# An attention layer and routed experts in one kernel: the order of VectorE's chains in routing, and what runs between routing and the experts

## The edit

The roots are worked out beside the statistics, ahead of VectorE's first read of the logits; the choice follows by itself, with the low parts of one expert's weights in eight of the passes; the slots follow the choice, beside the normalisation. The aggregation of the statistics is replaced by operations on all eight graphs at once, and the two weights of a token come from one reciprocal of 1 + exp(gap) and 1 + exp(-gap). The counts are carried in `base` and not in `taken`. GpSimd writes the ids, and the last scatter stands in the first block. The zero rows of the second list are written during the first expert tiles. TensorE's second product of the attention moves to the end of its own pass. The core of the diff:

```diff
+        def zero_tail(sp, l, e):
+            rows, width = ((firsts_dram, R1), (seconds_dram, R2))[l]
+            base = (e - l) * CAP
+            row = sp.value_load(tails[0:1, l, e:e + 1], min_val=base, max_val=base + TOKENS)
+            sp.dma_start(rows[bass.ds(row, TILE), :].rearrange("(c p) r -> p c r", p=P),
+                         zeros[:, :, 0:width]).then_inc(tails_zero[l], 16)
...
             def act_gap(act, j):
                 act.wait_ge(gap_ok, j + 1)
-                nc.scalar.activation(egap[:], gap[:], ACT.Exp).then_inc(egap_ok, 1)
+                for l, sign_of in enumerate((1.0, -1.0)):
+                    last = nc.scalar.activation(egap[:, :, l], gap[:], ACT.Exp, scale=sign_of)
+                last.then_inc(egap_ok, 1)
...
+            def dve_roots(dve, one, two, r):
+                chain = Chain(dve, root_step)
+                n = slice(0 if one is not None else 1, 2 if two is not None else 1)
+                m = slice(n.start, 3 if two is not None else 1)
+                if one is not None:
+                    dve.wait_ge(moment1_step, one + 1)
+                if two is not None:
+                    dve.wait_ge(moment2_step, 1)
+                even, odd = bn[r][:, n, :, 1], bn[r][:, n, :, 4]
+                chain.mark(nc.vector.tensor_tensor(apart[:, n, :], even, odd, ALU.subtract))
+                yield True
+                nc.vector.tensor_tensor(mean[r][:, n, :], even, odd, ALU.add)
+                yield True
+                chain.mark(nc.vector.tensor_tensor(within2[:, n, :], bn[r][:, n, :, 2], bn[r][:, n, :, 5], ALU.add))
+                chain.mark(nc.vector.scalar_tensor_tensor(apart[:, n, :], apart[:, n, :], 0.25, apart[:, n, :],
+                                                          ALU.mult, ALU.mult))
+                yield True
+                chain.follow()
+                chain.mark(nc.vector.scalar_tensor_tensor(vari[:, n, :], within2[:, n, :], 1.0 / D, apart[:, n, :],
+                                                          ALU.mult, ALU.add))
+                yield True
+                chain.follow()
+                if two is not None:
+                    nc.vector.tensor_scalar(var[:, 2, :], vari[:, 1, :], 1.0 + EPS, EPS * EPS, ALU.mult, ALU.add)
+                chain.mark(nc.vector.tensor_scalar(var[:, n, :], vari[:, n, :], EPS, None, ALU.add))
+                yield True
+                chain.follow()
+                if one is not None and one >= 2:
+                    dve.wait_ge(xn_ok, 2 * one - 2)
+                if two is not None and two >= 2:
+                    dve.wait_ge(xh2_ok, two - 1)
+                chain.mark(nc.vector.tensor_scalar(seed[:, m, :].bitcast(I32), var[:, m, :].bitcast(I32),
+                                                   -0.5, ROOT_SEED, ALU.mult, ALU.add))
+                yield True
+                src, dst = seed, root[r]
...
+                chain.mark(nc.vector.tensor_tensor(lower[:], picks[:, 0, :], picks[:, 1, :], ALU.is_gt))
+                yield True
...
+                yield True
+                chain.mark(nc.vector.tensor_scalar(sign[:], lower[:], 2.0, -1.0, ALU.mult, ALU.add))
+                yield True
+                chain.follow()
+                if j >= 1:
+                    dve.wait_ge(egap_ok, j)
+                nc.vector.tensor_tensor(gap[:], gap[:], sign[:], ALU.mult).then_inc(gap_ok, 1)
...
             def dve_place(dve, j):
                 r = j % NS
                 chain = Chain(dve, place_step)
-                nc.vector.tensor_copy(stage[r][:, :, ID].bitcast(I32), ids[:, j * OCT:(j + 1) * OCT])
-                yield True
-                nc.vector.tensor_tensor(lower[:, 0, :], picks[:, 0, :], picks[:, 1, :], ALU.is_gt)
-                yield True
-                chain.mark(nc.vector.tensor_tensor(lower[:, 1, :], picks[:, 0, :], picks[:, 1, :], ALU.is_lt))
-                yield True
                 dve.wait_ge(egap_ok, j + 1)
                 chain.mark(nc.vector.tensor_scalar(share[:], egap[:], 1.0, None, ALU.add))
                 yield True
                 chain.follow()
-                chain.mark(nc.vector.reciprocal(first[:], share[:]))
-                yield True
-                chain.follow()
-                chain.mark(nc.vector.tensor_tensor(other[:], egap[:], first[:], ALU.mult))
-                yield True
-                chain.mark(nc.vector.tensor_tensor(split[:], lower[:], first[:].unsqueeze(1).to_broadcast([P, 2, OCT]),
+                chain.mark(nc.vector.reciprocal(stage[r][:, :, SLOT2 + 1:WB + 1:WB - SLOT2 - 1], share[:]))
+                yield True
+                dve.wait_ge(rank_ps, j + 1)
+                nc.vector.tensor_tensor(place[:], rank_m[:, 0:2 * OCT * E].rearrange("p (b l) -> p b l", l=2 * E),
+                                        base[:].rearrange("p l e -> p (l e)").unsqueeze(1).to_broadcast([P, OCT, 2 * E]),
+                                        ALU.add).then_inc(place_ok, 1)
+                yield True
+                dve.wait_ge(place_ok, j + 1)
+                nc.vector.tensor_tensor(base[:].rearrange("p l e -> p (l e)"), base[:].rearrange("p l e -> p (l e)"),
+                                        rank_m[:, 2 * OCT * E:], ALU.add).then_inc(rank_read, 1)
+                yield True
+                chain.mark(nc.vector.tensor_tensor(chosen[:], hot[:, 0:OCT].rearrange("p b l e -> p b (l e)"), place[:],
                                                    ALU.mult))
-                yield True
-                chain.follow()
-                nc.vector.tensor_tensor(stage[r][:, :, SLOT2 + 1], split[:, 0, :], other[:], ALU.max)
-                yield True
-                chain.mark(nc.vector.tensor_tensor(stage[r][:, :, WB], split[:, 1, :], other[:], ALU.max))
-                yield True
-                dve.wait_ge(rank_ps, j + 1)
-                nc.vector.tensor_tensor(place[:], rank_m.rearrange("p (b l) -> p b l", l=2 * E),
-                                        region[:].rearrange("p l e -> p (l e)").unsqueeze(1).to_broadcast([P, OCT, 2 * E]),
-                                        ALU.add).then_inc(rank_read, 1)
-                yield True
-                dve.wait_ge(rank_read, j + 1)
-                chain.mark(nc.vector.tensor_tensor(chosen[:], hot[:].rearrange("p b l e -> p b (l e)"), place[:],
-                                                   ALU.mult))
-                yield True
-                chain.mark(nc.vector.tensor_reduce(new[:], hot[:].rearrange("p b l e -> p l e b"), AX.X, ALU.add))
                 yield True
                 chain.follow()
...
                 yield True
-                chain.mark(nc.vector.tensor_tensor(taken[:], taken[:], new[:], ALU.add))
-                yield True
-                chain.follow()
+                dve.wait_ge(rank_read, j + 1)
...
+            def act_weights(act, e):
                 act.wait_ge(cols_ok, 1)
-                for e in range(E):
-                    act.wait_ge(raw1_in[e // 2], 16)
-                    nc.scalar.activation(w1s[:, e, 0, :], raw1[:, e, :], ACT.Copy,
-                                         scale=cols[:, LG + e:LG + e + 1]).then_inc(high1, 1)
+                act.wait_ge(raw1_in[e // 2], 16)
+                nc.scalar.activation(w1s[:, e, 0, :], raw1[:, e, :], ACT.Copy,
+                                     scale=cols[:, LG + e:LG + e + 1]).then_inc(high1, 1)
+                act.wait_ge(raw2_in[e // 2], 32)
+                nc.scalar.copy(w2s[:, e, 0, :], raw2[:, e, :]).then_inc(high2, 1)
...
+            def dve_lows(dve, e):
+                dve.wait_ge(high1, e + 1)
+                dve.wait_ge(b1_ps, e + 1)
+                nc.vector.scalar_tensor_tensor(w1s[:, e, 1, :], raw1[:, e, :], cols[:, LG + e:LG + e + 1],
+                                               w1s[:, e, 0, :].bitcast(F32), ALU.mult, ALU.subtract).then_inc(low1, 1)
+                yield True
+                dve.wait_ge(high2, e + 1)
+                nc.vector.tensor_tensor(w2s[:, e, 1, :], raw2[:, e, :], w2s[:, e, 0, :].bitcast(F32),
+                                        ALU.subtract).then_inc(low2, 1)
+                yield True
+            WEIGHTS = 4
...
             def pe_iteration(pe, i, r):
-                if has(i - 1):
-                    pe_attend(pe, i - 1, 1 - r)
                 if has(i + 1):
                     pe_xnT(pe, i + 1)
                 if has(i - 2):
                     pe_xhT(pe, i - 2)
                 if has(i + 1):
                     pe_front(pe, i + 1, 0)
+                if has(i + 1):
+                    pe_front(pe, i + 1, 1)
                 if has(i - 2):
                     pe_logits(pe, i - 2)
-                if has(i + 1):
-                    pe_front(pe, i + 1, 1)
                 if has(i):
                     pe_prT(pe, i)
+                    pe_attend(pe, i, r)
                 if has(i - 2):
                     pe_ranks(pe, i - 2)
                     act_wh(act, i + 1, 1 - r, 1)
```

(104 more changed lines are left out.)

160 lines of the change are left out of this document (59 added, 101 removed).

## The program it belongs to

```python
x = x + gnn(layernorm(x), adj, W, a)            # x: (128 graphs, 128 nodes, 128)
x = x + ffn(layernorm(x), Wr, br, ln_g, ln_b, W1, b1, W2, b2)

def gnn(h, adj, W, a):                           # attention over the neighbours
    Wh = h @ W
    e = leaky_relu((Wh @ a1)[:, :, None] + (Wh @ a2)[:, None, :], 0.2)
    return softmax(where(adj == 0, -inf, e)) @ Wh

def ffn(x, ...):                                 # 16384 tokens, 8 experts, top 2
    top_p, top_idx = top_k(softmax(x @ Wr + br), 2)
    weights = top_p / sum(top_p)
    xe = layernorm(x) * ln_g[e] + ln_b[e]
    y[e] = gelu(xe @ W1[e] + b1[e]) @ W2[e] + b2[e]    # W1: 128x512, W2: 512x128
    return weights[0] * y[top_idx[0]] + weights[1] * y[top_idx[1]]
```

## Baseline

| | before |
|---|---|
| median of 3 runs | 880.68 us (878.29 to 880.78) |
| profiled execution, its own time | 876.57 us |
| its span | 874.8 us |
| VectorE busy | 704.4 us (81%), 2835 instructions |
| TensorE matmul busy | 723.1 us (83%) |
| ScalarE busy | 576.5 us (66%) |
| VectorE busy, 160 to 260 us | 96.51 of 100 us |
| TensorE busy, 310 to 330 and 330 to 350 us | 13.32 and 0.00 us |
| TensorE busy, 400 to 870 us | 449.81 of 470 us |

### Profiler output for the unedited kernel

How to read it: one execution, slowest core, us unless ns; L and a number is a source line. 1 busy time by engine, 2 the same in 40 slices (tenths; PEclk the granted TensorE clock), 3 DMA queues, 4 the chain that set the end, 5 groups by cost and what they waited for, 6 DMA issues and landing times.

```text
span 874.8 us, 19477 instructions
## 1 busy us (share of the span) xinstructions
PE 723.1 (83%) x4114; PEld 601.6 (69%) x4114; DVE 704.4 (81%) x2835; ACT 576.5 (66%) x1220; POOL 435.2 (50%) x447
## 2 busy tenths in 40 slices
PE   2887877787785460799999999999999999999990
PEld 1666766676675460588888888877888888888870
DVE  5689999999999890488888888877788878878870
ACT  2677767766775220577777777777777777777760
POOL 0004543453454613055655656666666657666663
PEclk9999999999997555799999999999999999999995
DMA  8612232421121286455674776788666556455320
GB/s 209 201 38 74 98 123 74 135 75 61 51 82 66 80 265 215 126 161 178 224 232 163 229 253 187 252 273 285 216 221 207 173 165 218 130 183 154 113 70 17
DMA packets 98785, 137.29 MB, mean 157 GB/s; under 512 B 11349, under 2 KB 79503, under 8 KB 98720
## 3 DMA queue, kind: packets, MB, share of 16 engines
q1 hardware_dynamic: 78944, 93.60, 34.6%
q0 software_dynamic: 18304, 42.39, 13.7%
q10 hardware_dynamic: 1472, 0.60, 0.3%
HBM read 53.19 MB, written 55.57 MB: 124 GB/s over the span
## 4 chain that ended last, share of the span: by engine, by line
PE 44%; issue 4%; SPq 4%; DMA 3%; POOL 3%; DVE 3%; ACT 1%; ACTq 0%; POOLq 0%; DVEq 0%
PE ps_l L1123 19%; PE ps_l L1135 18%; PE ps_x L1112 3%; PE ps_y L1144 3%; POOL out L1210 1%; SPq L1240 1%; DMA xs<-first_rows 1%; DVE hs L1192 1%; DMA second_rows<-xs 1%; SPq L1239 1%; POOL first_rows L111 1%; SPq L106 1%; DVE xs L1202 1%; DVE hs L1184 1%; DMA xs<-second_rows 1%
## 5 line engine op out<-in xcount | busy, mean ns | idle before, releaser
L1123 PE MATMUL ps_l<-xT,w1c 128*128 128x512 f32 x912 | 244.3, 403 | 2.1 <-DVE xT L1177 1.5
L111 POOL DMA_INDIRECT first_rows<-stage x128 | 126.3, 987 | 218.9 <-DVE stage L772 155.7
L1135 PE MATMUL ps_l<-hs,w2c 128*128 128x512 f32 x912 | 229.3, 400 | 0.0
L1192 DVE TENSOR_TENSOR hs<-hf,hs 128x512 fp32r<-128x512 f32 x304 | 211.0, 700 | 10.3 <-ACT hs L1164 2.2
L1216 POOL DMA_INDIRECT second_rows<-xs x152 | 152.7, 1005 | 121.2 <-DVE xs L1202 84.3
L1157 ACT ACTIVATE hf<-ps_l,bias 128x512 f32<-128x512 f32 x304 | 195.1, 689 | 21.8 <-DVE hs L1192 10.5
L1210 POOL DMA_INDIRECT out<-xs x152 | 154.2, 1015 | 87.8 <-DVE xs L1202 48.9
L1123 PEld LDWEIGHTS ps_l<-xT,w1c 128*128 128x128 f32 x912 | 166.9, 190 | 36.1 <-issue 2.9
L1135 PEld LDWEIGHTS ps_l<-hs,w2c 128*128 128x128 f32 x912 | 166.0, 189 | 32.6
L1184 DVE CAST hs<-hf 128x512 fp32r<-128x512 f32 x152 | 78.6, 517 | 76.7 <-ACT hf L1157 74.2
L1170 ACT ACTIVATE yT<-ps_l,bias 128x512 f32<-128x512 f32 x76 | 52.4, 690 | 99.9 <-PE ps_l L1135 99.9
(11 more groups left out here) (157 smaller groups left out, 999.2 us busy)
## 6 DMA issues: line engine op xcount, KB each, us to landing
xs<-first_rows SPq DMA_DIRECT2D x38, 520.0 KB, 4.0
xs<-second_rows SPq DMA_DIRECT2D x38, 516.0 KB, 3.9
w1c<-w1s SPq DMA_DIRECT2D x31, 512.0 KB
w2c<-w2s SPq DMA_DIRECT2D x31, 512.0 KB, 3.0
tok<-in_x SPq DMA_DIRECT2D x15, 512.0 KB, 5.0
first_rows<-zeros SPq DMA_DIRECT2D x8, 520.0 KB, 4.3
second_rows<-zeros SPq DMA_DIRECT2D x8, 516.0 KB, 5.7
second_rows<-xs POOLq DMA_INDIRECT x152
```

The costliest lines, as they stand in the source:

```text
L111: nc.gpsimd.indirect_dma_start(out=firsts_dram, out_offset=bass.IndirectOffsetOnAxis(ap=stage[r][:, b, SLOT1:SLOT1 + 1].bitcast(I32), axis=0),
L1123: last = nc.tensor.matmul(ps_l1[c][:], w1c[r][:, a, c * P:(c + 1) * P], xT[r][:, b, :], start=(n == 0), stop=(n == 2))
L1135: last = nc.tensor.matmul(ps_l2[:], w2c[r][:, a, c * D:(c + 1) * D], hs[r][:, b, c, :], start=(c == 0 and n == 0), stop=(c == HC - 1 and n ...
L1192: nc.vector.tensor_tensor(hs[q % 2][:, 1, c, :], hf[c][:], hs[q % 2][:, 0, c, :].bitcast(F32), ALU.subtract).then_inc(low_ok, 1)
```

## Timing with the edit

The kernel now needs 1.6% more time.

| | before | after |
|---|---|---|
| median | 880.66 us (878.29 to 880.78, 4 runs) | 893.42 us (892.72 to 896.62, 4 runs) |
| ratio to before | | 1.016 (95% interval 1.0127 to 1.0193) |
| profiled execution: its time, its span | 876.57 us, 874.8 us | 893.8 us, 891.9 us |
| last slots of the routing | 308.7 us | 339.2 us |
| from there to the first matmul of layer 1 | 47.9 us | 27.8 us |

The change made the kernel 12.8 us slower by the medians. The ratio and its interval are taken over all the runs and are not the quotient of the two medians. The two profiled executions lie 17.1 us apart in span, since the one of before was a quick one; the three stages account for that: plus 30.5 us, minus 20.1 us and plus 6.7 us.

What follows compares the result with a forecast made beforehand. VectorE was taken to bound the kernel up to the experts' first tiles. The terms, 15 + 8 + 9 - 2 - 23, gave plus 7 us; as some waits might shrink, the forecast was 886 us, range 874 to 896 us.

Steps and rivals of the forecast that it cites:

- The longer passes: VectorE's routing passes: plus 15 us over eleven full ones, about 8 us in the last four, 9 us for the weights.
- less 2 us at the start and the last placement: VectorE's routing: a shorter start and a shorter last placement give back some 2 us.
- bare steps: Full pass on VectorE: twelve dependent steps of the choice cost 1.6 us more, Newton steps outlasting the statistics some 1.7 us.
- The removed operations: Full pass on VectorE: sixteen aggregations, merged operations of weights and slots, and a short logits wait go, about 1.9 us together.
- The low parts: Weights' work moved from the gap into eight full VectorE passes: 0.67 us per expert's matrix, plus 9 us.
- The gap: Between routing and experts: zero writes of 9.6 us and last scatter, 12.1 plus about 1 us, go; minus 23 us.
- The zero writes among the first tiles: First expert tiles: zero writes moved there from the gap should cost under 1 us.
- The sum: Whole kernel: 15 + 8 + 9 - 2 - 23 = plus 7 us, before any shrinking of waits.
- expected shorter waits: In the passes: some waits may shrink too, taken as 2 us less.
- The other side: VectorE's passes: removed operations outweigh lost interleaving and the gap's gain stays, about 867 us; chance of faster 0.28.

## Looking back

### Why the prediction was right, and which terms were off

The forecast was slower, 886 us, within 874 to 896 us; the kernel took 893.4 us, 12.8 us more than the 880.7 us before. That is the forecast direction, near the upper end of the range.

The main cause is the order of VectorE's chains. In the kernel before, with that alone changed, so that the choice runs after statistics and roots, the time rose by 29.2 us (910.04 against 880.83 us). A dependent step of the choice takes 0.26 us alone; in the interleaved pass three steps of three chains took 0.29 us. VectorE was busy for 96.5 us of the 100 us from 160 to 260 us before, and so was the bound of the routing; a bare step, one that waits for the step before it with nothing in between, lengthens the pass. The new orders of TensorE and ScalarE are not the cause as far as the traces show: in the whole routing, which became 30.5 us longer, VectorE's waits for logits and exponentials grew by only 5 us, from 6.5 to 11.6 us, and 3.5 us of that came in the last pass. No run made those orders alone. With the parts in the gap and the first tiles alone the kernel before took 13.3 us less. The two runs together, 29.2 less 13.3, would make 15.9 us, near the 12.8 us measured.

**The longer passes.** The prediction had plus 1.4 us in each of eleven full passes, about 8 us in the last four, and 9 us for the low parts of the weights, less 2 us at the start and the last placement: plus 30 us in all. Measured: passes without weights went from mostly 16.8 us to between 18.1 and 18.6 us, the last ones, which have no new statistics, from 15.0 to 17.3 us, and the last slots came 30.5 us later. The working held inside a pass as well: it had 3.3 us for bare steps against 1.9 us saved, and the chains went from 5.8 us interleaved to 5.1 and 4.0 us one behind the other, 3.3 us more, against 2.0 us saved. That the total is so close is in part luck: the low parts cost less than the 9 us, and everything else 23.8 us where 21 were forecast. The start did not become shorter.

**The removed operations.** VectorE issues 285 instructions fewer (2550, not 2835). The slots' stage fell from 3.6 to 2.2 us, and the sixteen aggregations of each pass are gone. With them a pass saves 2.0 us. Yet VectorE's busy time rose from 704.4 to 711.9 us. The Trainium skill, "VectorE: DVE Perf Modes", section "Rules for kernel authors", says of chained operations: "Minimize op *count*, not sems". By that rule the change should have shortened the passes. The measurement decides otherwise here: the fewer operations saved 2.0 us of a pass, and the bare steps cost 3.3 us. What counts besides the number is whether the next operation has to wait for this one.

**The low parts.** Moved into eight passes, they cost 6.7 us there, by the difference to the changed kernel with the low parts back in the gap; 9 us were forecast, though sixteen operations of the 0.67 us that the prediction names would make 10.7 us. The choice shows 1.0 us more in each pass that has them, 8 us in all. They spare the gap 5.2 us. That kernel took 894.98 us, so this part of the change is neutral to within some 4 us.

**The gap.** The prediction had minus 23 us: 9.6 us of zero writes and some 13 us of the last scatter. Measured: minus 20.1 us in the gap. The mechanism was right, the size 3 us too large. Two parts of that show in the trace: the seven zero writes that stay take 10.8 us to issue and not 9.8 us, beside the last scatter, and SyncE waits 1.5 us at the block's end and not 0.2 us, for something that the profile does not name. With the zero writes and the scatter alone moved in the kernel before, the gap fell by 18.8 us; there the low parts of the first matrix, no longer hidden under the second block of zero writes, held up the loads of the weights by 3.4 us.

**The zero writes among the first tiles.** The prediction said that they cost under 1 us. This is the term that was most mis-sized: the experts took 524.9 us and not 518.2. TensorE waited 4.8 us of these 6.7 us for rows whose loads stood in SyncE's queue behind zero writes. With the zeros issued from ScalarE's queue that wait fell to 0.4 us, but ScalarE's output activation was then late, and the experts still took 522.8 us. The gap's part alone, cost in the first tiles included, made the kernel before faster by 13.3 us (864.69 against 878.0 us).

**The sum.** 30 less 23 less 2 for expected shorter waits gave plus 5 us. By the profiled executions, 17.1 us apart, 12 us are missing: 3 us in the gap, 6 us in the first tiles, 2 us for waits that did not shrink (11.6 us against 6.5), and half a microsecond in the passes. By the medians, 12.8 us apart, 7 us are missing; the profiled execution of before took 876.6 us where the median is 880.7.

**The other side.** The prediction's strongest way to a faster kernel was that the removed operations outweigh the lost interleaving. It didn't come. Nor does it come by taking the order back: the changed kernel with all chains in one alternation took 936.77 us, and 897.11 us with the old orders of TensorE and ScalarE as well. There VectorE's own work in a pass was 16.5 us with the weights, but it waited 5 us for the logits, in a loop of 21.6 us through roots, normalisation, front and logits. Passes without weights took 17.4 to 17.8 us, less than in the changed kernel. So interleaving still saves VectorE's time after the change, and the passes with weights give it back in that loop. Whether the old order with the weights outside the passes would make the kernel faster was not tried.

### What to carry to other kernels

- Price a small VectorE operation by what surrounds it: here a step of a chain that ran alone took 0.26 us, about twice the 0.13 us or so that it added between steps of other chains. Count bare dependent steps, not instructions, when chains are taken apart.
- Interleaved chains share their waits too. If one of them reads another engine's result, all wait, and a loop over the engines can then set the pass (21.6 us here, with 16.5 us of VectorE's work); check that loop before shortening the engine that looks like the bound.
- A change with several parts hides its good one: here the gap's part alone is worth 13 us. And work moved out of a gap into a busy stage is not free, however small: see which loads queue behind it. Here TensorE waited 4.8 us for rows behind zero writes.

### What the runs showed of the hardware

TensorE's granted clock over 160 to 260 us is 0.83 after the change, though it shows as busier than before (columns: stretch, its length, busy time and instructions of TensorE, its weight loads, VectorE, ScalarE and GpSimd, then the clock, the share of the DMA engines and GB/s):

```profile
160.00:260.00 100.00, 81.98 (x554) 71.36 (x554) 92.58 (x502) 69.31 (x208) 40.85 (x45) 0.83 0.21 70
```

Before, it was 0.98 over the same stretch, with 77.31 us busy for 614 instructions and not 81.98 us for 554. With the choice alone moved behind the roots in the kernel before it was 0.86. A mean of 0.83 is a mixture of the two levels, 2.4 GHz and 1.2 GHz. One pause in each pass has grown: ahead of the transposes of the normalised rows TensorE waited 2.42 us for ScalarE's copies in a pass of the changed kernel, and 1.44 us in one of before. Whether the lower clock cost anything in the changed kernel was not tried; VectorE was the bound of its passes, where it waited for TensorE's logits for 4.8 us ahead of the last pass, and 4.7 us before the change. In the last pass, where that wait grew from 1.8 to 4.9 us, TensorE had the lower level after the change (0.50) and nearly so before (0.58).

VectorE's busy time does not show bare steps: over 160 to 260 us it was busy for 96.5 us with 665 instructions before, and for 95.1 us with only 600 once the choice alone was moved behind the roots.
